# Cross-attention and mixture-of-experts kernel: matmul fillers in the last batch, a split scatter, a final sum in eight parts, and adjacent tokens per partition

## The chip, the core and the metric

The kernel runs on one core of one Trainium2 chip. The metric is the device time of one execution in microseconds, as the median of several runs. TensorE's clock has two levels here, 2.4 and 1.2 GHz; the profile gives the level as a granted share, 1.00 or 0.50.

## What is computed

Two residual layers over `x` of shape (8, 256, 128): a cross-attention to a context of 512 rows and to the 256 latent rows themselves, and a mixture of eight experts of which each token takes two.

```python
def _layernorm(x, axis=-1, eps=1e-05): ...
# attention: per batch b (8), m = 256 latents, n = 512 context rows, 2 heads of 64
xn = layernorm(ctx, ln_x_g, ln_x_b); ln = layernorm(_layernorm(x), ln_l_g, ln_l_b)
q = ln @ Wq.T
kv = jnp.concatenate([xn @ Wkv.T, ln @ Wlkv.T], axis=1)          # 768 keys
qn = rmsnorm(q, qn_g) * SCALE; kn = rmsnorm(k, kn_g)
attn = softmax(where(mask, qn @ kn.T, -max))
x = x + (attn @ v) @ Wo.T + bo
# experts: xs = _layernorm(x), 8 experts, hidden size 342, 2 per token
dist = sqrt(maximum(|xs|^2 + |c|^2 - 2 xs @ centroid.T, 1e-12))
w, sel = top_k(dist, 2); w = softmax(w)
for e in range(8):
    h = silu(xs @ Wg[e] + bg[e]) * (xs @ W1[e] + b1[e])
    out += we[:, e] * (h @ W2[e] + b2[e])
x = x + out
```

## The kernel before

**Attention stage.** The eight batches are pipelined over each other. `pe_body`, `dve_body`, `act_body` and `pool_body` (L1258, L840, L1054, L519) are the programs of the engines for one batch b; inside, batch b's attention goes in four units u (two tiles of 128 latents by two heads). One unit is `pe_scores` (L1195, into the bank `S_ps`), `dve_max` on VectorE (L671), `act_exp` on ScalarE (L1020), `pe_pT` (six transposes into `Ta` and `Tb`, L1211 and L1215), `act_pT` (copies to SBUF) and `pe_pv` (L1225, into `O_ps`). Between the units of batch b stand the preparation of the next batch (`pe_prep`, banks `M0` and `M1`) and the tail of the batch before (`pe_post`, bank `X_ps`, steps 0 to 4: transpose of the attention's output, `Wo`, transpose of the normalised rows, distances to the centroids, and the count of each token's place in its expert's list). Each engine runs its program in the order in which it is written; waits are semaphores. For the last batch (b = 7, `last`) there is nothing left to prepare. Then `O_ps` stands alone with the tails of batches 6 and 7, and VectorE also computes the table (`dve_table`, `later` = 0) from the counts of the first six batches: which tile of rows belongs to which expert. The count behind the table is the matmul at L1263, which waits for `before_done`, set by `dve_place` (L745) of batch 5.

**Routing.** `pool_router`, `pool_weights` and `pool_scatter` (L463, L478, L489) on GpSimd turn a batch's distances into weights and write its rows with four indirect DMAs (L497) to `sorted_rows` in DRAM, sorted by expert.

**Expert stage.** 39 tiles of 128 rows. SyncE loads tile t from `sorted_rows` into slot t mod 8 of a ring (`load_tile`, L407, DMA at L411), when the result of tile t - 8 has left that slot (`y_out`). On TensorE tile t's program (L1381) is: transpose of tile t+1 (`xT_step`, L1336), the six gate and up matmuls of tile t (`gu_step`, L1345), the transposes of the hidden values of tile t-1 (`hT_step`, L1356), the output of tile t-2 (`y_step`, L1366 and L1367). GpSimd sends each finished tile to `results` by an indirect DMA (`send`, L586), in order of tiles. The tail of batch 7 runs inside tiles 0 to 8: `send(0)` is preceded by its `pool_rstd3`, `send(4)` by `pool_router`, `pool_weights` and the whole `pool_scatter` of batch 7. The first 17 tiles (`TAKEN`) hold rows of the first six batches only; tiles from 17 on wait for the second table and for all scatters. The expert's number of a tile is read on TensorE's sequencer: `group` (L1374) loads one packed number for eight tiles, and shifts take each expert out of it. At tile 17 (the head of a loop that runs twice) and at tile 33 two such numbers are loaded.

**The end.** After the last send has landed, SyncE reads `results` back in four parts of 5, 5, 4 and 2 token tiles (L426), VectorE (parts 0, 2, 3) and GpSimd (part 1) add the two results of each token and the residual (`add_results`, L341, adds at L345 and L347), and SyncE stores each part (L429).

**Layout.** Token t*128 + p of a batch lies in partition p at index t. A load of `x` thus moves pieces of 512 bytes, one of the context pieces of 384, one of `results` pieces of 1,024.

Of the kernel before, what the change touches and what calls it, by code (L numbers as in the profile page):

```python
# [92 lines left out]
def build(nc, a, out):  # L93
    with ExitStack() as ctx:
# [131 lines left out]
        PARTS = ((0, 5), (5, 5), (10, 4), (14, 2))  # L226
# [5 lines left out]
        out_sb = [t[:, 0:n * D].rearrange("p (t d) -> p t d", d=D) for t, (_, n) in zip((sm[0], sm[1], prob[0], prob[1]), PARTS)]  # L232
# [90 lines left out]
        y_back = [sem(f"y_back{i}") for i in range(4)]  # L323
        out_set = [sem(f"out_set{i}") for i in range(4)]
# [9 lines left out]
        res_v = results.rearrange("(t p k) d -> p t k d", p=P, k=TOP)  # L334
# [22 lines left out]
        def load_rows(sp, n):  # L357
            q = par(n)
            if not isinstance(n, int):
                held(sp, (cn_done, lin(n, 1, 1 - 2)),  # L360
                         (xz_done, lin(n, 1, 1 - 2)),
                         (xb_done, lin(n, 1, 1 - 2)))
            sp.dma_start(xs[q][:], x_v[:, bass.ds(lin(n, QT, 0), QT), :]).then_inc(rows_in[q], 16)
            sp.dma_start(cs[q][:], c_v[:, bass.ds(lin(n, CT, 0), CT), :]).then_inc(rows_in[q], 16)
# [9 lines left out]
        def tiles(eng, step):  # L374
# [7 lines left out]
            for t in range(TAKEN + LOOPS * RING, TILES):  # L382
                step(t)

        @block.sync
        def _(sp):
# [36 lines left out]
            for q in range(RING):  # L423
                sp.wait_ge(y_out[q], 16 * len(range(q, TILES, RING)))
            for j, (at, n) in enumerate(PARTS):
                sp.dma_start(y_in[j], res_v[:, at:at + n, :, :]).then_inc(y_back[j], 16)  # L426
            for j, (at, n) in enumerate(PARTS):
                sp.wait_ge(out_set[j], 2)
                sp.dma_start(out_v[:, at:at + n, :], out_sb[j]).then_inc(stored, 16)  # L429
# [106 lines left out]
        def _(p):  # L536
# [55 lines left out]
            add_results(p, nc.gpsimd, 1)  # L592
# [296 lines left out]
        def _(v):  # L889
# [89 lines left out]
            for j in (0, 2, 3):  # L979
                add_results(v, nc.vector, j)  # L980
# [105 lines left out]
        def _(s):  # L1086
# [68 lines left out]
            y_step(TILES - 1)  # L1155

# [100 lines left out]

        def pe_body(t_, b, first=False, last=False, ahead=True):  # L1258
            n, m, f = after(b, 1), after(b, -1), after(b, 2)
            pe_pT(t_, b, 0)  # L1260
            if last:
                t_.wait_ge(before_done, 2 * EARLY)
                nc.tensor.matmul(M0[:, 0:E], ones[:], before[:], start=True, stop=True).then_inc(counted, 1)  # L1263
            if not first:
                pe_post(t_, m, 0)
            pe_scores(t_, b, 1)
            pe_pv(t_, b, 0)
            if not last:
# [5 lines left out]
            if not first:  # L1274
                pe_post(t_, m, 1)
            if not last:
# [3 lines left out]
            pe_pv(t_, b, 2)  # L1280
            if not last:
# [12 lines left out]
            if not first:  # L1294
# [4 lines left out]

        def keep_busy(times):  # L1300

            for _ in range(times):
                nc.tensor.matmul(Ta[:, 0:3 * D], eye[:], wqkv_l[:], start=True, stop=True)

        @block.tensor
        def _(t_):
# [7 lines left out]
            keep_busy(3)  # L1314
            pe_prep(t_, 0, 6)
            keep_busy(2)
            pe_prep(t_, 0, 7)
            keep_busy(1)
# [55 lines left out]
            def group(g):  # L1374

                n = t_.value_load(group_at[0:1, bass.ds(lin(g, 1, 0), 1)], min_val=0, max_val=E ** RING - 1)
                return [(n >> (3 * k)) & (E - 1) for k in range(RING)]

            experts = {}

            def tile(t):  # L1381

                if isinstance(t, int):
                    if t == 0:
                        experts[0] = expert_of(0)
                    elif t < TAKEN and t % RING == 1:
                        experts.update(zip(range(t, t + RING), group(t // RING)))
                    elif t == TAKEN + LOOPS * RING:
# [73 lines left out]
```

## Time and profile before

| | us |
|---|---|
| median of 3 runs | 347.74 |
| lowest and highest | 346.87, 353.15 |
| the profiled execution's own time | 346.24 |
| its span, first to last instruction | 344.2 |
| attention stage, to the first transpose of the expert stage | 0 to 210.2 |
| expert stage, to the landing of the last result | 210.2 to 327.3 |
| final sum and stores, and the end of the program | 327.3 to 344.2 |

In the span TensorE's matmuls are busy 286.5 us (83%), VectorE 221.3 us (64%), GpSimd 173.8 us (50%), ScalarE 168.5 us (49%); the mean granted clock is 0.916. How to read it: an engine's share is a mean over stages, and what counts is what ends last in each; the 2 us between span and device time are around the program and not in the trace. Matmul durations double where the granted clock is 0.50.

### The profile page before, as it was taken

To read this page: it belongs to the slowest core of one execution; us is meant where nothing else is said; L and a number is where in the kernel's file an instruction comes from. 1 tells how busy PE (TensorE), PEld (TensorE's weight loads), DVE (VectorE), ACT (ScalarE), POOL (GpSimd) and SP (SyncE) were. 2 spreads that over 40 slices of the span, in tenths; PEclk is the share of its full clock that TensorE was granted. 3 is DMA by queue.
4 is the path that set the end of the run, shared out by engine and by line. 5 is a ranking of instruction groups with operands and counts; after the bars stand their busy time and mean duration, and the time that the engine had idled before them with its cause. 6 is when DMAs were issued, how large, how long until landed. Compare 5 with 4: busy or idle time off the path is not lost. (4 is left out here: it accounts for less than half of the span.)

```text
span 344.2 us, 6934 instructions
## 1 busy us (share of the span) xinstructions
PE 286.5 (83%) x1690; PEld 224.8 (65%) x1691; DVE 221.3 (64%) x723; ACT 168.5 (49%) x399; POOL 173.8 (50%) x243
## 2 busy tenths in 40 slices
PE   0879989999999999999998988988498989989300
PEld 0546667677677687676766768887487978978200
DVE  4358566895978968779465554868275656756123
ACT  0435657557475674664742424555155656655100
POOL 4780512667678575775736215547533433434312
PEclk9999999999999999999996565999699999999655
DMA  5930400405004032030210002111212121120083
GB/s 161 283 49 3 140 2 10 133 10 152 12 32 140 0 115 56 25 110 1 75 61 10 23 9 62 34 48 39 70 37 60 44 64 44 52 58 25 0 261 104
DMA packets 24027, 22.49 MB, mean 65 GB/s; under 512 B 7325, under 2 KB 20502, under 8 KB 24000
## 3 DMA queue, kind: packets, MB, share of 16 engines
q1 hardware_dynamic: 21344, 16.71, 17.2%
q0 software_dynamic: 2656, 5.47, 5.4%
q8 instruction: 12, 0.20, 0.3%
q14 instruction: 15, 0.12, 0.1%
HBM read 15.65 MB, written 6.80 MB: 65 GB/s over the span
## 5 line engine op out<-in xcount | busy, mean ns | idle before, releaser
L586 POOL DMA_INDIRECT results<-kvq x39 | 38.5, 988 | 57.1 <-DVE kvq L946 54.1
L1020 ACT ACTIVATE prob<-sm,negmax 128x768 f32<-128x768 f32 x32 | 30.0, 937 | 54.1 <-DVE negmax L671 54.1
L1225 PEld LDWEIGHTS O_ps<-kvq,pT 128*128 128x128 f32 x384 | 49.0, 204 | 8.9 <-issue 8.9
L1225 PE MATMUL O_ps<-kvq,pT 128*128 128x64 f32 x384 | 53.3, 292 | 0.0
L671 DVE CUSTOM_DVE_ANT_0 sm<-S_ps,mbias,nrq 128x768 f32<-128x768 f32 x32 | 32.4, 1013 | 23.5 <-PE S_ps L1203 12.7
L497 POOL DMA_INDIRECT sorted_rows<-rows_out,pos x32 | 32.3, 1009 | 14.5 <-POOL rows_out L487 7.2
L1202 PE MATMUL S_ps<-kT,qT 64*128 64x512 f32 x64 | 38.0, 675 | 1.1 <-DVE kT L641 0.2
L1366 PE MATMUL O_ps<-w_parts,hT_hi 115*128 x117 | 33.8, 357 | 6.2 <-DVE kvq L946 5.6
L1366 PEld LDWEIGHTS O_ps<-w_parts,hT_hi 115*128 115x128 f32 x117 | 22.6, 193 | 12.4 <-issue 11.5
L940 DVE TENSOR_TENSOR hT_lo<-M,hT_hi 114x384 fp32r<-114x384 f32 x39 | 21.7, 556 | 10.6 <-ACT hT_hi L1129 10.6
L512 POOL TENSOR_TENSOR rms<-ssf,neghalf 128x8 f32<-128x8 f32 x16 | 27.1, 1693 | 1.3
L1367 PE MATMUL O_ps<-w_parts,hT_lo 115*128 x117 | 26.5, 226 | 0.0
L1129 ACT CAST hT_hi<-M 114x384 fp32r<-114x384 f32 x39 | 18.7, 479 | 14.7 <-PE M L1356 14.7
L1136 ACT ACTIVATE kvq<-O_ps,kvq 128x128 f32<-128x128 f32 x39 | 14.3, 367 | 20.9 <-PE O_ps L1367 20.9
L928 DVE TENSOR_TENSOR xT_lo<-M,xT_hi 128x128 fp32r<-128x128 f32 x39 | 11.3, 289 | 20.6 <-ACT xT_hi L1117 20.2
L1203 PEld LDWEIGHTS S_ps<-kT,qT 64*128 64x128 f32 x64 | 12.6, 196 | 16.8 <-issue 16.8
L1367 PEld LDWEIGHTS O_ps<-w_parts,hT_lo 115*128 115x128 f32 x117 | 23.0, 197 | 0.0
L470 POOL TENSOR_TENSOR dist<-best,half_ 128x4 f32<-128x4 f32 x8 | 8.2, 1025 | 27.8 <-DVE best L732 27.8
L1123 ACT ACTIVATE pT<-S_ps 128x342 f32<-128x342 f32 x39 | 17.8, 458 | 8.3 <-PE S_ps L1345 6.6
L1027 ACT COPY pT<-Ta 128x384 f32<-128x384 f32 x32 | 15.5, 484 | 9.3 <-PE Ta L1211 9.2
L1336 PE MATMUL M<-eye,kvq 128*128 128x128 f32 x39 | 11.9, 306 | 9.6 <-DMA kvq<-sorted_rows 4.8
L1356 PE MATMUL M<-eye,prob 128*114 128x128 f32 x117 | 19.5, 276 | 0.6 <-DVE hT_lo L940 0.6
(193 smaller groups left out, 709.7 us busy)
## 6 DMA issues: line engine op xcount, KB each, us to landing
w_in<-in_w SPq DMA_DIRECT2D x8, 342.0 KB
w_last<-in_w_last SPq DMA_DIRECT2D x8, 342.0 KB
kvq<-sorted_rows SPq DMA_DIRECT2D x39, 65.0 KB, 1.9
cs<-in_ctx SPq DMA_DIRECT2D x8, 192.0 KB, 4.4
w_in<-in_w SPq DMA_DIRECT2D x8, 172.5 KB
kvq<-results SPq DMA_DIRECT2D x2, 640.0 KB, 5.3
sorted_rows<-pad_row POOLq DMA_DIRECT2D x8, 130.0 KB, 5.9
xs<-in_x SPq DMA_DIRECT2D x8, 128.0 KB, 3.6
```

Source lines behind the costliest of these rows:

```text
L497: nc.gpsimd.indirect_dma_start(out=sorted_rows[:, :], out_offset=bass.IndirectOffsetOnAxis(ap=pos[q][:, TOP * t + k:TOP * t + k + 1], axis=0),
L512: nc.gpsimd.tensor_tensor(rms[:, c0:c1], ssf[:, c0:c1], neghalf[:, 0:c1 - c0], ALU.pow).then_inc(rms_done, 1)
L586: nc.gpsimd.indirect_dma_start(out=results[:, :], out_offset=bass.IndirectOffsetOnAxis(ap=xt[q].bitcast(U32)[:, D + 1:ROW], axis=0), in_=y ...
L671: nc.vector.tensor_tensor_reduce(out=sm[q][:], in0=S_ps[:, 0:NK], in1=mbias[par(b)][:], scale=nrq[:, par(b), u:u + 1], scalar=3e38, op0=AL ...
L940: nc.vector.tensor_tensor(hT_lo[q][0:HP, :], HT_ps[0:HP, 0:HC * P], hT_hi[q][0:HP, :].bitcast(F32), ALU.subtract).then_inc(hT_lo_set, 1)
L1020: nc.scalar.activation(prob[q][:], sm[q][:], ACT.Exp, bias=negmax[:, q:q + 1], scale=-1.0, accum_out=den[:, u:u + 1]).then_inc(prob_ready, 1)
L1129: nc.scalar.copy(hT_hi[q][0:HP, :], HT_ps[0:HP, 0:HC * P]).then_inc(hT_hi_set, 1)
L1202: nc.tensor.matmul(S_ps[:, 0:M], qT[q][r, t * P:(t + 1) * P], kT[q][r, 0:M], start=True, stop=True)
L1225: ins = nc.tensor.matmul(O_ps[:, u * DH:(u + 1) * DH], pT[q][:, j * P:(j + 1) * P], kvq[par(b)][:, j, D + h * DH:D + (h + 1) * DH], start= ...
L1356: ins = nc.tensor.transpose(HT_ps[0:HP, c * P:(c + 1) * P], hid[q][:, c * HP:(c + 1) * HP], eye[:])
L1366: nc.tensor.matmul(Y_ps, hT_hi[q][:, c * P:(c + 1) * P], piece, start=(c == 0), stop=False)
L1367: ins = nc.tensor.matmul(Y_ps[:, 0:D], hT_lo[q][:, c * P:(c + 1) * P], piece[:, 0:D], start=False, stop=(c == HC - 1))
```

## The change

It does the following.

1. In the last batch and at its border, order and fillers on TensorE. `keep_busy` gets a bank as argument and moves up. Batch 6 ends with two fillers into `M1` (each a matmul of the identity with the 384 columns of `wqkv_l`, whose result nobody reads) in place of step 4 of batch 5's tail, which goes into batch 7 behind the transposes of unit 0. Step 0 of batch 6's tail moves from before the scores of unit 1 to behind `pe_pv` of unit 0, and a filler follows each of the first three `pe_pv`.
2. `pool_scatter` of batch 7 no longer runs whole ahead of `send(4)`: two of its four DMAs go ahead of `send(6)`, two ahead of `send(7)`.
3. The numbers of the experts are taken out of the packed number tile by tile (`member`), and not in one list.
4. The final sum has eight parts, one per batch (2 token tiles each). A function `finish` issues loads and stores: SyncE for the even parts, ScalarE for the odd ones. VectorE adds parts 0, 1, 3, 4, 6, 7, GpSimd 2 and 5.
5. Tokens p*2 and p*2+1 of a batch lie in partition p (context rows p*4 to p*4+3), in all loads and stores; the mask and the table of result slots are permuted on the host to match. The pieces become 1,024 bytes for `x` and `out`, 1,536 for the context, 2,048 for `results`.

```diff
-        PARTS = ((0, 5), (5, 5), (10, 4), (14, 2))
+        PARTS = tuple((QT * j, QT) for j in range(B))
...
-        x_v = a["x"].rearrange("(t p) d -> p t d", p=P)
-        c_v = a["ctx"].rearrange("(t p) d -> p t d", p=P)
-        out_v = out.rearrange("(t p) d -> p t d", p=P)
+        x_v = a["x"].rearrange("(b p t) d -> p b t d", p=P, t=QT)
+        c_v = a["ctx"].rearrange("(b p t) d -> p b t d", p=P, t=CT)
+        out_v = out.rearrange("(b p t) d -> p b t d", p=P, t=QT)
...
-        res_v = results.rearrange("(t p k) d -> p t k d", p=P, k=TOP)
+        res_v = results.rearrange("(b p t k) d -> p b (t k d)", p=P, t=QT, k=TOP)
...
+        def finish(eng, first):
+            for q in range(RING):
+                eng.wait_ge(y_out[q], 16 * len(range(q, TILES, RING)))
+            for j in range(first, B, 2):
+                eng.dma_start(y_in[j].rearrange("p (b t) k d -> p b (t k d)", t=QT), res_v[:, j:j + 1, :]).then_inc(y_back[j], 16)
+            for j in range(first, B, 2):
+                eng.wait_ge(out_set[j], 2)
+                eng.dma_start(out_v[:, j:j + 1, :, :].rearrange("p b t d -> p b (t d)"), out_sb[j].rearrange("p (b t) d -> p b (t d)", t=QT)).then_inc(stored, 16)
...
-                    pool_scatter(p, 7)
+                if t in (6, 7):
+                    pool_scatter(p, 7, (t - 6,))
...
-            add_results(p, nc.gpsimd, 1)
+            for j in (2, 5):
+                add_results(p, nc.gpsimd, j)
...
-            for j in (0, 2, 3):
+            for j in (0, 1, 3, 4, 6, 7):
                 add_results(v, nc.vector, j)
...
+        def keep_busy(bank_, times):
+
+            for _ in range(times):
+                nc.tensor.matmul(bank_[:, 0:3 * D], eye[:], wqkv_l[:], start=True, stop=True)
+
         def pe_body(t_, b, first=False, last=False, ahead=True):
             n, m, f = after(b, 1), after(b, -1), after(b, 2)
             pe_pT(t_, b, 0)
             if last:
+                pe_post(t_, after(m, -1), 4)
                 t_.wait_ge(before_done, 2 * EARLY)
                 nc.tensor.matmul(M0[:, 0:E], ones[:], before[:], start=True, stop=True).then_inc(counted, 1)
-            if not first:
+            elif not first:
                 pe_post(t_, m, 0)
             pe_scores(t_, b, 1)
             pe_pv(t_, b, 0)
+            if last:
+                pe_post(t_, m, 0)
+                keep_busy(M1, 1)
...
+            if last:
+                keep_busy(M1, 1)
...
+            if last:
+                keep_busy(M1, 1)
...
-            if not first:
+            if not first and (ahead or last):
                 pe_post(t_, m, 4)
...
+            elif not last:
+                keep_busy(M1, 2)
...
-                return [(n >> (3 * k)) & (E - 1) for k in range(RING)]
+                return t_.value_load(group_at[0:1, bass.ds(lin(g, 1, 0), 1)], min_val=0, max_val=E ** RING - 1)
+
+            def member(n, k):
+                return (n >> (3 * k)) & (E - 1)
...
+                elif (at - 1) % RING == 0:
+                    if at >= TAKEN:
+                        behind = group((t[0], GROUPS - 1, 1)) if at == TAKEN else group(GROUPS + LOOPS - 1)
+                        for k in (RING - 2, RING - 1):
+                            experts[at - RING + k] = member(behind, k)
+                    packed[0] = group(t // RING) if isinstance(t, int) else group((t[0], GROUPS, 1))
+                if at:
+                    experts[at] = member(packed[0], (at - 1) % RING)
```

## Rows read from the trace of the kernel before

**Rows 1.** The page's second part: granted clock, tenths, 40 slices of 8.6 us.
```profile
PEclk9999999999999999999996565999699999999655
```

**Rows 2.** Windows: length, busy us of PE, PEld, DVE, ACT, POOL, clock, DMA share, GB/s.
```profile
140.00:160.00 20.00, 19.50 (x123) 14.97 (x121) 15.64 (x54) 11.84 (x28) 13.21 (x19) 1.00 0.18 58
...
185.00:190.00 5.00, 5.00 (x15) 3.19 (x14) 1.10 (x3) 1.30 (x3) 3.33 (x6) 0.50 0.06 17
...
240.00:250.00 10.00, 5.19 (x29) 4.76 (x27) 3.18 (x13) 2.21 (x7) 5.02 (x6) 0.66 0.24 67
```

**Rows 3.** Windows of one microsecond, TensorE alone: busy us, granted clock, DMA.
```profile
182.00:183.00 1.00, 0.31 (x3) 1.00 0.00 0
```

**Rows 4.** Timeline of TensorE's matmuls: start, us, line, tiles [idle before <- releaser].
```profile
17.20 2.18 PE L1303 MATMUL Ta<-wqkv_l,eye 128*128 128x384 f32 x6
...
158.01 1.53 PE L1225 MATMUL O_ps<-kvq,pT 128*128 128x64 f32 x12
...
162.35 0.49 PE L1211 MATMUL Ta<-eye,prob 128*128 128x128 f32 x3
...
173.82 1.12 PE L1202 MATMUL S_ps<-kT,qT 64*128 64x512 f32 x2
...
183.40 0.62 PE L1211 MATMUL Ta<-eye,prob 128*128 128x128 f32 x3
...
185.13 2.07 PE L1202 MATMUL S_ps<-kT,qT 64*128 64x512 f32 x2
...
210.19 0.45 PE L1336 MATMUL M<-eye,kvq 128*128 128x128 f32 x1
...
245.41 0.47 PE L1336 MATMUL M<-eye,kvq 128*128 128x128 f32 x1 [4.81 <-DMA kvq<-sorted_rows]
```

**Rows 5.** Timeline of VectorE in batch 7: the maxima of units 1, 2, 3.
```profile
188.19 1.02 DVE L671 CUSTOM_DVE_ANT_0 sm<-S_ps,mbias,nrq 128x768 f32<-128x768 f32 x1 [3.11 <-PE S_ps L1203]
...
195.19 1.02 DVE L671 CUSTOM_DVE_ANT_0 sm<-S_ps,mbias,nrq 128x768 f32<-128x768 f32 x1 [1.55 <-PE S_ps L1203]
...
201.99 1.02 DVE L671 CUSTOM_DVE_ANT_0 sm<-S_ps,mbias,nrq 128x768 f32<-128x768 f32 x1 [1.77 <-issue]
```

**Rows 6.** Timeline of GpSimd: end of batch 7's weights, scatter's first DMA, send(4).
```profile
234.10 0.20 POOL L487 TENSOR_TENSOR rows_out<-egap,rows_out 128x2 f32<-128x2 f32 x1
235.20 1.10 POOL L497 DMA_INDIRECT sorted_rows<-rows_out,pos  x1 [0.89 <-POOL rows_out L487]
...
240.39 1.00 POOL L586 DMA_INDIRECT results<-kvq  x1 [0.30 <-issue]
```

**Rows 7.** The chain of waits after the stall: gate matmuls of tiles 14 and 15.
```profile
254.69 0.51 PE S_ps L1345 x3
...
256.99 0.57 PE S_ps L1345 x3
```

**Rows 8.** TensorE's sequencer at L1376, by source line: ns min/median/max.
```profile
L1376 PEldq FUSED_REGOPS  x10: 46/151/156, 212.4 to 302.8; - x10
L1376 PEldq TENSOR_LOAD <-group_at x8: 298/308/315, 212.0 to 302.4; - x8
```

**Rows 9.** The chain of waits: the read-back of the results, part 2's landing.
```profile
328.43 6.92 DMA kvq<-results
```

**Rows 10.** Windows of one microsecond in that read-back: busy us of DVE, clock, DMA share, GB/s.
```profile
331.00:332.00 1.00, 0.00 (x1) 0.50 1.09 368
```

**Rows 11.** Timeline of the adds: GpSimd's second of part 1, VectorE's of parts 2, 3.
```profile
335.51 1.93 POOL L347 TENSOR_TENSOR sm<-sm,xb 128x640 f32<-128x640 f32 x1
336.09 1.90 DVE L347 TENSOR_TENSOR prob<-prob,xb 128x512 f32<-128x512 f32 x1
...
338.36 0.43 DVE L347 TENSOR_TENSOR prob<-prob,xb 128x256 f32<-128x256 f32 x1
```

**Rows 12.** The page's sixth part: the last store, KB, median us from issue to landing.
```profile
out<-prob SPq DMA_DIRECT2D x1, 128.0 KB, 2.2
```

**Rows 13.** Timeline of VectorE at the start of the program.
```profile
3.69 0.49 DVE L600 BATCH_NORM_STATS2 stat<-xs 128x6 f32<-128x128 f32 x2 [1.24 <-DMA cs<-in_ctx]
```

More of the change, by code:

```diff
@@ L231, in build @@
             used[j % 2] += n * TOP * D
-        out_sb = [t[:, 0:n * D].rearrange("p (t d) -> p t d", d=D) for t, (_, n) in zip((sm[0], sm[1], prob[0], prob[1]), PARTS)]
+        out_sb = [t[:, k * QT * D:(k + 1) * QT * D].rearrange("p (t d) -> p t d", d=D) for t in (sm[0], sm[1], prob[0], prob[1]) for k in range(2)]
         S_ps = bank("S_ps", [P, 1024])
@@ L322, in build @@
         y_set = sem("y_set")
-        y_back = [sem(f"y_back{i}") for i in range(4)]
-        out_set = [sem(f"out_set{i}") for i in range(4)]
+        y_back = [sem(f"y_back{i}") for i in range(B)]
+        out_set = [sem(f"out_set{i}") for i in range(B)]
         stored = sem("stored")
         col = {n: cols[:, i:i + 1] for i, n in enumerate(COLS)}
-        x_v = a["x"].rearrange("(t p) d -> p t d", p=P)
-        c_v = a["ctx"].rearrange("(t p) d -> p t d", p=P)
-        out_v = out.rearrange("(t p) d -> p t d", p=P)
+        x_v = a["x"].rearrange("(b p t) d -> p b t d", p=P, t=QT)
+        c_v = a["ctx"].rearrange("(b p t) d -> p b t d", p=P, t=CT)
+        out_v = out.rearrange("(b p t) d -> p b t d", p=P, t=QT)
         w1_v = a["w1"].rearrange("p (e n) -> p e n", e=E)
@@ L421, in _ @@
             tiles(sp, load_tile)
[L423 to L429, printed above, removed]
+            finish(sp, 0)
             sp.wait_ge(stored, 16 * len(PARTS))
@@ L1298, in pe_body @@
                 pe_prep(t_, f, 3)
-        def keep_busy(times):
-            for _ in range(times):
-                nc.tensor.matmul(Ta[:, 0:3 * D], eye[:], wqkv_l[:], start=True, stop=True)
+            elif not last:
+                keep_busy(M1, 2)
         @block.tensor
@@ L1374, in group @@
             def group(g):
-                n = t_.value_load(group_at[0:1, bass.ds(lin(g, 1, 0), 1)], min_val=0, max_val=E ** RING - 1)
-                return [(n >> (3 * k)) & (E - 1) for k in range(RING)]
+                return t_.value_load(group_at[0:1, bass.ds(lin(g, 1, 0), 1)], min_val=0, max_val=E ** RING - 1)
+            def member(n, k):
+                return (n >> (3 * k)) & (E - 1)
             experts = {}
+            packed = [None]
             def tile(t):
[L1383 to L1388, printed above, removed]
-                        experts.update(zip(range(t - RING, t + RING), group(GROUPS + LOOPS - 1) + group(GROUPS + LOOPS)))
-                elif t[1] == TAKEN:
-                    experts.update(zip(range(TAKEN - RING, TAKEN), group((t[0], GROUPS - 1, 1))))
-                    experts.update(zip(range(TAKEN, TAKEN + RING), group((t[0], GROUPS, 1))))
-                at = t if isinstance(t, int) else t[1]
+                at = t if isinstance(t, int) else t[1]
+                if t == 0:
+                    experts[0] = expert_of(0)
+                elif (at - 1) % RING == 0:
[6 more added lines that the diff above has]
+                    experts[at] = member(packed[0], (at - 1) % RING)
                 if t != TILES - 1:
@@ L1430 @@
         "ctx": g["ctx_768"].reshape(B * M, C),
-        "mask": g["mask_BxS2_bk0"],
+        "mask": g["mask_BxS2_bk0"].reshape(B, P, CT).transpose(0, 2, 1).reshape(B, M),
         "wqkv_l": np.concatenate([xa["Wlkv"], xa["Wq"]]).T,
```

14 lines of the change are left out of this document (8 added, 6 removed).

## The prediction

> **What bounds the kernel now.** I read the page's slices first. The granted clock is full over the attention stage, then there are three low places: slices 22 to 26, one slice near 245 us, and the end [rows 1]. The windows say what TensorE does in them. In a normal batch it is busy 19.50 of 20 us at full clock; from 185 to 200 us it is just as busy (three windows of 5.00 of 5.00, one of them shown) at 0.50 [rows 2]. So it bounds both stretches, and in the second each matmul costs twice its time: the pair of 64x512 score matmuls takes 1.12 us in batch 6 and 2.07 in batch 7 [rows 4]. Ahead of the fall lies a microsecond in which it works 0.31 us [rows 3]: batch 6 has nothing to prepare at its end, and waits for the routing of batch 5.
>
> The timeline of TensorE gives the price of a batch from its first transposes of probabilities: 162.35 to 183.40 for batch 6, 21.05 us, which includes the preparation of batch 7; 183.40 to 210.19 for batch 7, 26.8 us, without any [rows 4]. The second low place is a stop of the expert stage: TensorE waits 4.81 us for the rows of tile 12 [rows 4], and the ten microseconds around hold 5.19 us of its work [rows 2]. GpSimd's timeline tells why. It computes batch 7's weights until 234.30, scatters from 235.20, and comes to send(4) at 240.39; tile 12's transpose starts 5.0 us after that, at 245.41, since it needs the slot of tile 4: result landed, SyncE's issue, rows landed [rows 4, 6]. The rest of the expert stage runs at one tile in 2.30 us [rows 7]. At the end nothing overlaps: read-back 6.92 us to the landing of its third part at 335.35, with the DMA engines full [rows 9, 10], the last adds, and a store of 2.2 us [rows 11, 12], then about 3 us of leaving the program.
>
> **Fillers and order in the last batch.** Three such filler calls early in the program take 2.18 us for six matmul records, about 0.7 us per call [rows 4]. The two at the end of batch 6 (1.3 us) start when its last `pe_pv` ends, at 182.3, and run to 183.6. What hides them is the wait for routing; without it they cost 1.3. The transposes of batch 7 follow at about 183.6 and not 183.40 [rows 4]. Then come two new waits. Step 4 of batch 5's tail now stands directly before the count, so TensorE waits for four small VectorE operations of `dve_place`, some 0.7 us. Behind this wait stand the scores of unit 1; they began at 185.13 [rows 4], and I get 185.3, no loss, because the tail of batch 6 no longer stands before them. The other wait is ScalarE's: `act_oT` stands ahead of `act_exp` of unit 1, and its releaser moves behind `pe_pv` of unit 0. At full clock scores (1.12 for 512 of 768 keys, so 1.5) and pv (1.5) end near 188.3 [rows 4], the exponential starts near 188.9 instead of 187.9: 1.0 us lost.
>
> What full clock gives. Bound from batch 6: 26.8 - 21.05 = 5.75 us if batch 7 runs like batch 6; it has less work on TensorE, but VectorE and ScalarE then set the pace, with the table between the maxima. Bound from VectorE: ahead of the maxima of units 1, 2 and 3 it idles 3.11, 1.55 and 1.77 us for scores [rows 5], together 6.4, which a faster TensorE can take away at most ahead of the last maximum; the 1.0 of ScalarE comes off: 5.4. Behind the last maximum the transposes, posts and pv of unit 3 halve, but the exponential, the copies and the distances between them do not; a filler, table and copies take the remainder. I take **5.6**, range 4 to 8.
>
> If the clock is still full when the expert stage starts, its first tiles gain too. They ran at half clock from 210.19 to about 214.5 [rows 1, 4], so at most 2.2 us, less the ScalarE and VectorE steps that the first tile waits for in a row: **1.4**. The tail of batch 6 on GpSimd moves up nearly as far and has no one waiting.
>
> Is the clock kept? It fell once the stretch with the idle microsecond was over [rows 3], and stayed low for 15 us in which TensorE was busy throughout [rows 2]. The Trainium skill, page "TensorE: Matmul & The Clock Gate", section on what is actually happening, says that the default is the half clock and that activity releases it. By its plain reading the fillers at the border would be all that is needed and those inside superfluous; the trace disagrees in that 5.00 of 5.00 us busy stand beside 0.50 there. The sum is the same by either. The fillers inside stand where TensorE waits for maximum and exponential (2.2 us against 1.5 us of pv), so at full clock they cost nothing beyond 0.2 us.
>
> **The scatter.** One indirect DMA occupies GpSimd 1.3 us (four from 235.20 to 240.39 [rows 6]). In the new order, in the old time base: send(4) takes the place of the scatter at 235.2, and tile 12's rows land at 240.2, when TensorE wants them (245.41 - 4.81 = 240.6): no wait. send(5) needs the result of tile 5, one tile later, about 237.3. Then two scatters, send(6), two scatters: send(6) at about 241.3, send(7) at 245.2. With 5.0 us each, the transposes of tiles 14 and 15 can run at 246.3 and 250.2. TensorE wants them at 245.6 and, after that wait, 248.7. So some 2 us of waiting stay, in two pieces. Tile 15 ran at 254.6 [rows 7]: gain **4.3**. It is at most 4.81 plus the half clock of some 3.5 us behind the stall (1.7), 6.5; at least 2.6, if the two pieces bring the clock down once more. Tile 17 and later wait for all scatters, which end 5 us later than before and still ahead of these loads.
>
> **The experts' numbers.** Nothing is removed. The sequencer shows eight loads of packed numbers with 10 register operations beside them [rows 8], not the 64 extractions of a list; these already happen at their uses. The two loads at the loop's head stay. **0**, range -0.3 to 0.3.
>
> **Adjacent tokens.** The loads of the attention stage are prefetched; only the first is waited for, by VectorE, 1.24 us [rows 13]. Fewer, longer pieces bring the context a little earlier: **0.2**, from 0 to 1.0.
>
> **The final sum.** 2 MB in pieces of 1,024 bytes went at 368 GB/s with the engines full [rows 10]. The fourth part, 256 KB, lands at that rate 0.7 us behind the third, near 336.1. Pieces twice as long should not be slower; 0 to 1.4 us are to be won, I take 0.8. The parts land in pairs, the last pair near 335.3. Behind it stand two adds of two parts on VectorE, 0.43 us each (the last one was 0.43 for 256 elements [rows 11]): 1.7, end at 337.0, against 338.79 now. GpSimd's parts, at 1.93 us for 640 elements [rows 11] about 0.8 per add, lie ahead. VectorE's add of 512 elements took 1.90 us beside it, about 1.1 more than 0.43 per 256 gives [rows 11], so I allow 0.4 to 1.1 of delay if part 5 comes late. Last store issued at 337.1, 2.2 to land [rows 12]. Gain **1.8**, range 0.3 to 2.8.
>
> Two rules of the Trainium skill speak against this part. "DMA: Bandwidth & Descriptors", section "Issuing engines are not separate DMA queues", says that a second issuer saves only the time of issuing; by it and by the full engines [rows 10] ScalarE's four issues bring nothing of their own, and the gain is all from the shorter last add. "SBUF — State Buffer", section "SBUF: two separate sides", says that the port pair that VectorE and GpSimd share is an exclusive lock; the add of 1.90 us agrees [rows 11]. With every GpSimd add in VectorE's way the sum for this part would be 0.7 and the whole 1.1 us longer.
>
> **Sum.** 5.6 + 1.4 + 4.3 + 0 + 0.2 + 1.8 = 13.3 us. The profiled execution took 346.2 us (span 344.2 and 2.0 around it): 332.9. The median shown is 1.5 above it; I add half of that: 333.7.
>
> **Rivals.**
> 1. *Clock held only in part.* It falls again inside batch 7 or at the start of the experts, where fillers and a wait for VectorE's table meet. For: the border of the two stages is a string of short waits. The last batch then gives 2 to 3 of 7.0, the whole 9: 338.
> 2. *The junction gains nothing.* The two new waits bring the clock down as before and the fillers run at half rate. Fillers cost 1.4 each inside the batch; three are 4.2, of which the waits at unit 1 hide about 1.5. Gain 4.3 + 0.2 + 1.8 - 2.7 = 3.6: 343.5, no measurable change. Against: the fillers at the border cover just the idle microsecond.
> 3. *The stall goes whole.* GpSimd is quicker between its DMAs than I put it, or tile 14 is wanted later: 6.5 for the scatter, and 2.8 for the end: 330.5.
> 4. *Slower than before.* Half clock from batch 6's end through the expert stage, because the fillers are not what the clock needs and the split scatter turns one stall into several idle pieces that keep it low. Price: a tile at half clock costs about 1 us more than 2.30 [rows 7]; the last batch costs 2.7 + the 1.0 of ScalarE. This outweighs the other parts (6.3) from the third tile at half clock on; with ten such tiles the time is about 354. Against: the clock came back by itself near 215 and 249, on expert tiles [rows 1].
> 5. *The final sum gives nothing*, the other parts as forecast: 335.5.
>
> **How the numbers follow.** Forecast 0.47, rival 1 0.17, rival 2 0.12, rival 3 0.11, rival 4 0.03, rival 5 0.10. The forecast is the likeliest case, 333.7. The range reaches to rival 3's side, 329.5, and to 339.0 behind rival 1; outside are rivals 2 and 4 and a little at either end. About 2% (6.9 us) is what a measurement of this kernel tells from no change, as the three runs lie 6 us apart. Faster needs less than 340.8: forecast, rivals 1, 3 and 5, 0.84. Within 2%: rival 2 and the edge of rival 1, 0.13. Slower: 0.03.
>
> **What would show it.** Junction right: granted clock 1.00 from 183 to the end of the last batch, first transpose of the experts near 204.6, TensorE's idle before the count matmul near 0.7. Wrong: 0.50 in those windows. Scatter right: the wait of L1336 for `sorted_rows` is 1 to 3 us, at tiles 14 and 15, and not 4.8 at tile 12; send(4) ahead of L497. Experts' numbers: L1376 still eight loads, with the stops at tiles 17, 25 and 33. End right: the last result landed to the end of the span shrinks from 16.9 to about 15.1 us; adds of 256 elements near 0.43 on VectorE. The prediction falls if the clock in batch 7 is low, or if full clock there brings under 4 us because VectorE's table sets the pace.

## The result, and the profile after

| us | before | changed |
|---|---|---|
| median of 4 runs each | 348.22 | 337.23 |
| lowest and highest | 346.87, 353.15 | 335.71, 340.26 |
| profiled execution | 346.24 | 335.71 |
| its span | 344.2 | 333.9 |

The changed kernel takes 0.970 of the time, 95% interval 0.963 to 0.978: faster. A second measurement gave 0.974 (0.968 to 0.980). The ratios leave disturbed runs out and the medians do not, so for this kernel, whose runs differ mainly in how long the clock was low, a ratio can lie nearer to 1 than the two medians do.

The page's second part, of the changed kernel, to be read beside [rows 1]:

```profile
PEclk9999999999999999999799996899999998999755
```

The broad low place in slices 22 to 26 is gone, and so is the one at 245 us. In their place are three single ones, near 160, 205 and 276 us.

To see what each is worth I cut both traces at the same events: the first transposes of batch 7, the first transpose of the expert stage, the gate matmuls of tile 2, those of tile 17, and SyncE's first read-back. The windows between them hold, in order: length, busy us of PE, PEld, DVE, ACT, POOL, granted clock, DMA share, GB/s. Before:

```profile
183.40:210.19 26.79, 25.53 (x107) 19.52 (x106) 13.53 (x59) 10.01 (x20) 9.09 (x15) 0.57 0.08 21
210.19:215.58 5.39, 4.52 (x28) 4.18 (x24) 2.37 (x11) 1.76 (x6) 3.58 (x7) 0.61 0.25 62
215.58:262.98 47.40, 38.17 (x260) 34.03 (x258) 30.96 (x104) 23.25 (x63) 23.98 (x29) 0.93 0.17 48
262.98:327.43 64.45, 54.18 (x366) 48.59 (x365) 36.97 (x91) 33.48 (x90) 24.55 (x25) 0.94 0.16 42
327.43:344.23 16.80, 0.00 (x0) 0.00 (x0) 5.01 (x6) 0.00 (x0) 3.46 (x2) 0.50 0.62 187
```

The same windows of the changed kernel:

```profile
183.60:204.85 21.25, 18.25 (x114) 13.21 (x113) 13.46 (x59) 9.52 (x20) 9.22 (x15) 0.97 0.07 20
204.85:210.78 5.93, 5.10 (x27) 4.71 (x25) 2.43 (x11) 1.75 (x6) 4.12 (x7) 0.54 0.32 74
210.78:253.32 42.54, 37.19 (x259) 32.74 (x258) 31.16 (x104) 23.41 (x63) 23.62 (x29) 1.00 0.19 54
253.32:318.58 65.26, 55.08 (x366) 49.73 (x365) 36.94 (x91) 33.55 (x90) 24.27 (x25) 0.93 0.15 41
318.58:333.87 15.29, 0.00 (x0) 0.00 (x0) 6.52 (x12) 0.00 (x0) 3.41 (x4) 0.50 0.56 206
```

From this the account of the 10.36 us of span:

| stage | before | changed | gain | forecast |
|---|---|---|---|---|
| up to batch 7 | 183.40 | 183.60 | -0.20 | 0.2 |
| batch 7 | 26.79 | 21.25 | 5.54 | 5.6 |
| first expert tiles | 5.39 | 5.93 | -0.54 | 1.4 |
| tiles 2 to 16 (the stall) | 47.40 | 42.54 | 4.86 | 4.3 |
| tile 17 to read-back | 64.45 | 65.26 | -0.81 | 0 |
| the end | 16.80 | 15.29 | 1.51 | 1.8 |

TensorE's timeline of the changed kernel (start, us, line, tiles, idle before), for batch 7 and the experts' start, against [rows 4]:

```profile
182.25 1.51 PE L1269 MATMUL M<-wqkv_l,eye 128*128 128x384 f32 x4
183.60 0.49 PE L1219 MATMUL Ta<-eye,prob 128*128 128x128 f32 x3
...
185.10 0.18 PE L1277 MATMUL M<-before,ones 128*128 128x8 bf16 x1 [0.57 <-DVE before L763]
185.21 1.12 PE L1210 MATMUL S_ps<-kT,qT 64*128 64x512 f32 x2
...
204.85 0.45 PE L1354 MATMUL M<-eye,kvq 128*128 128x128 f32 x1
206.14 0.45 PE L1354 MATMUL M<-eye,kvq 128*128 128x128 f32 x1 [0.83 <-DVE xT_lo L935]
```

The fillers run from 182.25, the score matmuls take 1.12 us where they took 2.07, and the experts begin at 204.85. But the first transpose there takes 0.45, as before: it runs at half clock. Two windows of TensorE show that the clock falls just ahead of it:

```profile
203.00:204.00 1.00, 1.00 (x9) 1.00 (x9) 0.80 (x7) 0.99 (x2) 0.65 (x1) 0.76 0.22 60
204.00:210.00 6.00, 5.17 (x25) 4.85 (x25) 2.27 (x12) 1.86 (x6) 4.34 (x8) 0.50 0.30 69
```

Ahead of the fall TensorE had waited for the last unit: the window from 200 to 203 us has 1.93 us of its work.

GpSimd's timeline shows the split scatter, L592 the sends and L502 the scatter's DMAs (send(4), send(5), two of the scatter, send(6), two more, send(7)); it answers to [rows 6]:

```profile
229.32 0.20 POOL L492 TENSOR_TENSOR rows_out<-egap,rows_out 128x2 f32<-128x2 f32 x1
230.09 1.10 POOL L592 DMA_INDIRECT results<-kvq  x1 [0.58 <-issue]
231.50 0.97 POOL L592 DMA_INDIRECT results<-kvq  x1 [0.30 <-issue]
232.77 0.95 POOL L502 DMA_INDIRECT sorted_rows<-rows_out,pos  x1 [0.30 <-issue]
...
235.30 0.99 POOL L592 DMA_INDIRECT results<-kvq  x1 [0.30 <-issue]
...
239.12 0.98 POOL L592 DMA_INDIRECT results<-kvq  x1 [0.31 <-issue]
```

And TensorE's timeline at the 15th and 16th transposes, tiles 14 and 15:

```profile
241.42 0.33 PE L1354 MATMUL M<-eye,kvq 128*128 128x128 f32 x1 [0.48 <-DMA kvq<-sorted_rows]
244.63 0.33 PE L1354 MATMUL M<-eye,kvq 128*128 128x128 f32 x1 [0.64 <-DMA kvq<-sorted_rows]
```

The 4.81 us at tile 12 [rows 4] have become 0.48 and 0.64, at the two tiles that the prediction named.

### The profile page after: what moved, and what is told of

Its sections match the earlier page's. It is cut to its first block, busy times and chain, and to the rows that moved or that the text cites. A ratio compares the mean times of both kernels' runs of the same rounds, so it can differ in the third digit from the quotient of the medians.

```text
span 333.9 us, 6973 instructions
## 1 busy us (share of the span) xinstructions
PE 281.5 (84%) x1700; PEld 220.3 (66%) x1701; DVE 223.0 (67%) x729; ACT 168.4 (50%) x399; POOL 173.6 (52%) x245
## 4 chain that ended last, share of the span: by engine, by line
PE 59%; DVE 12%; issue 10%; POOL 8%; DMA 4%; SPq 2%; ACT 2%; DVEq 0%; POOLq 0%; ACTq 0%
PE S_ps L1210 8%; PE O_ps L1233 8%; PE O_ps L1384 6%; PE S_ps L1363 5%; PE M L1189 4%; PE M L1183 4%; PE M L1374 3%; PE Ta L1219 3%; PE Tb L1223 3%; PE S_ps L1211 3%; PE Ta L1363 3%; PE Tb L1363 2%; POOL rms L517 2%; PE O_ps L1385 2%; POOL sorted_rows L566 2%
## 5 line engine op out<-in xcount | busy, mean ns | idle before, releaser
L592 POOL DMA_INDIRECT results<-kvq x39 | 38.3, 982 | 54.1 <-DVE kvq L953 51.8
L1233 PEld LDWEIGHTS O_ps<-kvq,pT 128*128 128x128 f32 x384 | 45.8, 193 | 8.6 <-issue 8.6
L1233 PE MATMUL O_ps<-kvq,pT 128*128 128x64 f32 x384 | 50.1, 281 | 0.2 <-ACT pT L1036 0.2
L502 POOL DMA_INDIRECT sorted_rows<-rows_out,pos x32 | 32.5, 1017 | 13.9 <-issue 7.3
L1210 PE MATMUL S_ps<-kT,qT 64*128 64x512 f32 x64 | 35.7, 637 | 1.1 <-DVE kT L648 0.2
L935 DVE TENSOR_TENSOR xT_lo<-M,xT_hi 128x128 fp32r<-128x128 f32 x39 | 11.3, 289 | 16.5 <-ACT xT_hi L1124 16.1
L514 POOL TENSOR_SCALAR ssf<-ss 128x8 f32<-128x8 f32 x16 | 5.3, 329 | 30.3 <-DVE ss L655 29.8
```

Source lines behind the costliest of these rows:

```text
L502: nc.gpsimd.indirect_dma_start(out=sorted_rows[:, :], out_offset=bass.IndirectOffsetOnAxis(ap=pos[q][:, TOP * t + k:TOP * t + k + 1], axis=0),
L592: nc.gpsimd.indirect_dma_start(out=results[:, :], out_offset=bass.IndirectOffsetOnAxis(ap=xt[q].bitcast(U32)[:, D + 1:ROW], axis=0), in_=y ...
L1210: nc.tensor.matmul(S_ps[:, 0:M], qT[q][r, t * P:(t + 1) * P], kT[q][r, 0:M], start=True, stop=True)
L1233: ins = nc.tensor.matmul(O_ps[:, u * DH:(u + 1) * DH], pT[q][:, j * P:(j + 1) * P], kvq[par(b)][:, j, D + h * DH:D + (h + 1) * DH], start= ...
```

## The experiments

Times are medians, and the total time of a kernel is compared with runs of the kernel before on the same chip. Stage windows are compared with the one trace of the kernel before, from the first measurement. Each trace is a single execution, and lines of code that are left out of an edit are marked by three dots.

### One part alone

The junction alone, part 1 of the change, in the kernel before:

```diff
+                pe_post(t_, after(m, -1), 4)
                 t_.wait_ge(before_done, 2 * EARLY)
...
+            elif not last:
+                keep_busy(M1, 2)
```

> The kernel before with part 1 alone (order and fillers of the last batch). Theory: full clock through the last batch gives 5.5 us there (first transpose of the experts near 204.9 and not 210.2), the first expert tiles give half a microsecond back, the stall at tile 12 stays at about 4.8 us: 5 us in all, ratio 0.985. Rival: the stall takes part of the gain back, because GpSimd's chain does not move up as far as TensorE's; then the stall grows to 6 us or more and the whole gives 3 us or less, ratio above 0.991.

Measured: 345.57 us against 342.15, ratio 1.011 (1.002 to 1.019). No gain, rather a small loss, and yet the part does its work inside batch 7. Its stage windows:

```profile
186.04:207.06 21.02, 18.07 (x115) 12.96 (x113) 13.30 (x58) 9.52 (x20) 7.02 (x10) 0.99 0.07 20
207.06:213.33 6.27, 5.50 (x26) 5.11 (x24) 2.59 (x11) 1.97 (x6) 4.31 (x8) 0.50 0.28 68
213.33:260.86 47.53, 38.99 (x258) 34.96 (x257) 30.95 (x103) 23.19 (x63) 23.90 (x29) 0.92 0.17 48
260.86:328.17 67.31, 57.09 (x365) 51.63 (x365) 36.94 (x91) 33.49 (x90) 24.55 (x25) 0.89 0.15 40
```

Batch 7 is 5.8 us shorter than before. It starts 2.6 us later, the experts' first tiles take 0.9 more, and tile 17 to the read-back 2.9 more at a mean clock of 0.89. Those three sum to 6.4. So the gain was there and went into clock falls outside the window of batch 7.

The later start has two such falls in it, of some 3.4 us each: one near 72 us, which part 1 does not touch, and one from 183.4 to 186.8, under the two fillers at the border. These then take 2.87 us where they take 1.51 in the changed kernel's trace:

```profile
183.37 2.87 PE L1261 MATMUL M<-wqkv_l,eye 128*128 128x384 f32 x4
```

So the border fillers do not hold the clock in every execution. Of the nine traces with them it fell there in three (this one, the one with fillers at the border only, and the one without GpSimd's adds). In all three it was back before the scores of unit 1, and the loss stands ahead of the window of batch 7. Whether part 1 makes falls elsewhere likelier is open: three of its four runs have a mean clock of 0.924, four of the seven of the kernel before 0.935 to 0.944, and only one run has a trace.

The split scatter alone, part 2:

```diff
-                    pool_scatter(p, 7)
+                if t in (6, 7):
+                    pool_scatter(p, 7, (t - 6,))
```

> The kernel before with part 2 alone (the split scatter). Theory: tile 12 does not wait, TensorE's waits for rows of sorted_rows sum to about 1 us at later tiles, the clock does not fall near 242; from the first transpose of the experts to tile 17 4.9 us less; ratio 0.986. Rival: the gain of this stretch in the changed kernel came from the earlier start of the stage; then alone it gives 3 us or less, ratio above 0.991.

Measured: 343.12 against 342.15, ratio 0.996 (0.987 to 1.006): no difference in the total. The third window, tiles 2 to 16, of its traced execution (345.27 us, the longest of the four):

```profile
215.40:260.25 44.85, 38.77 (x259) 34.59 (x257) 31.00 (x103) 23.23 (x63) 22.97 (x28) 0.95 0.17 49
```

2.55 us less than before, with 1.7 us of waiting for rows left, at one tile, and the clock at 0.95. In the whole change the same window has 42.54 at 1.00. The stall is repaired by this part, but only half of the 4.86 us shows while the clock is low for some 4 us of the window.

The final sum in eight parts with two issuers alone, part 4, on the old layout:

```diff
+        PARTS = tuple((QT * j, QT) for j in range(B))
...
+            finish(s, 1)
```

> The kernel before with part 4 alone: eight parts, two issuers, in the old layout, so pieces of 1,024 bytes are read and of 512 written. Theory: the read-back goes at the old 350 GB/s, which costs 0.5 to 0.7 us against the pieces of 2,048; the adds set the end; about 1 us less than before from the last landing of a result to the end (16.9 us), ratio 0.997. Rival: the pieces matter and the parts do not: no gain.

Measured: 347.80 (339.37 to 350.54), too spread for a ratio. The end takes 16.51 us, 0.3 less than before.

The layout alone, part 5, with four parts of four token tiles:

```diff
-        res_v = results.rearrange("(t p k) d -> p t k d", p=P, k=TOP)
+        res_v = results.rearrange("(b p t k) d -> p b (t k d)", p=P, t=QT, k=TOP)
```

> The kernel before with part 5 alone: adjacent tokens, long pieces, and four parts of four token tiles each in place of 5, 5, 4 and 2 (a part must hold whole batches). Theory: at the start at most 0.7 us, at the end the read-back is 0.5 us shorter, but the last part is twice as large, so its two adds cost 0.7 us more: no difference, ratio 0.997 to 1.001. Rival: the long pieces carry the gain at the end: 1.5 us less, ratio 0.995.

Measured: 346.07, ratio 1.014 (1.011 to 1.018), with batch 7 wholly at half clock (28.22 us). All four runs have a mean clock of 0.905 to 0.909, the kernel before 0.906 to 0.944 on this chip; why is open. The end:

```profile
328.96:344.23 15.27, 0.00 (x0) 0.00 (x0) 5.01 (x6) 0.00 (x0) 3.03 (x2) 0.50 0.59 206
```

15.27 us, the same as the whole change. That is not the price of the long pieces alone, because the four even parts also make GpSimd's part smaller and put it earlier: 512 elements per partition in place of 640, with four token tiles ahead of it in place of five. GpSimd's adds, whose end sets the end of the program (shown below), are here and before:

```profile
334.34 1.25 POOL L345 TENSOR_TENSOR sm<-kvq 128x512 f32<-128x512 f32 x1 [6.67 <-DMA kvq<-results]
335.68 1.78 POOL L347 TENSOR_TENSOR sm<-sm,xb 128x512 f32<-128x512 f32 x1
```

```profile
333.91 1.52 POOL L345 TENSOR_TENSOR sm<-kvq 128x640 f32<-128x640 f32 x1 [7.76 <-DMA kvq<-results]
```

They begin 5.4 us behind the read-back in place of 6.5, and take 3.1 in place of 3.5. The cleaner pair is the eight parts with short pieces against the whole change, which has the same parts and long pieces: 16.51 against 15.29. By these traces the layout gives 1.2 of the 1.5 us, the eight parts 0.3. In the read-back itself the changed kernel moves 404 GB/s in the window from 321 to 322 us, against 368 [rows 10].

None of the four parts alone shortens the total beyond its interval. What each is worth stands in its stage only.

### The change once more, and with parts undone

The changed kernel again:

> The changed kernel itself once more, beside the kernel before on this chip, since the time of both moves by up to 2% from run to run with the places where the clock drops. Theory: the gain is a matter of the stages (5.5 in batch 7, 4.9 to tile 17, 1.5 at the end) and returns as 10 to 12 us, ratio 0.965 to 0.972, with the mean clock near 0.95 against 0.91 to 0.94. Rival: a good part of the 11 us was the luck of the clock of the first chip; then the ratio is above 0.98.

Measured: 336.72 (332.21 to 341.64, 12 runs) against 346.76 (340.77 to 349.22, 17 runs), ratio 0.974 (0.968 to 0.980). Its first two stage windows:

```profile
184.68:205.49 20.81, 17.80 (x115) 12.68 (x113) 13.46 (x59) 9.51 (x20) 8.90 (x13) 1.00 0.07 20
205.49:211.77 6.28, 5.51 (x27) 5.11 (x24) 2.60 (x11) 1.97 (x6) 4.33 (x8) 0.50 0.35 72
```

The fall at the start of the experts comes back; the one near 276 us does not. Two others come, near 23 and 94 us, and batch 7 starts at 184.68.

No fillers in batch 7 or at its border, only the new order:

```diff
-                keep_busy(M1, 1)
...
-            elif not last:
-                keep_busy(M1, 2)
```

> The changed kernel without all five new fillers, its new order kept. Theory: the fillers are what keeps the clock; without them it falls at the border of batches 6 and 7 as before, batch 7 takes 26 to 28 us in place of 21.25, and the whole is 5 us slower than the changed kernel. Rival: the new order carries the gain; batch 7 stays under 23 us.

Fillers at the border only:

```diff
             pe_pv(t_, b, 0)
             if last:
                 pe_post(t_, m, 0)
-                keep_busy(M1, 1)
```

> The changed kernel with the two fillers at the end of batch 6 only, without the three inside batch 7. Theory: the clock lives past the border and falls one step later, in the waits for maximum and exponential; batch 7 takes 24 to 26 us. Rival: the border is the only weak place; the clock stays full and batch 7 takes 21.0 us, 0.2 less than with the inner fillers.

Measured: 340.69 (ratio 0.987, 0.978 to 0.997) and 341.50 (0.989, 0.979 to 1.000). Batch 7 without fillers, then with those at the border only:

```profile
183.92:213.28 29.36, 26.14 (x107) 20.09 (x108) 14.09 (x62) 9.84 (x20) 9.49 (x16) 0.56 0.07 19
```

```profile
184.99:212.12 27.13, 23.91 (x108) 18.65 (x107) 13.35 (x58) 9.74 (x20) 7.66 (x12) 0.63 0.07 20
```

Without fillers the new order costs time: 29.36 us at a clock of 0.56, against 28.21 and 28.22 in the old order with the clock at 0.50 throughout (the final-sum run and the layout run). TensorE waits 1.39 us for the exponential of unit 1 there, and not at all in the kernel before. That is about the 1.0 us of ScalarE's wait that the prediction set against the gain.

With the border fillers only, the clock is low under them, full from 186 to 189 us, and low again. The window from 190 to 200 us, in that kernel and in the junction alone, whose border fillers also ran at half clock but which has the fillers inside:

```profile
190.00:200.00 10.00, 8.61 (x31) 6.19 (x31) 4.87 (x21) 4.27 (x9) 1.98 (x3) 0.50 0.06 20
```

```profile
190.00:200.00 10.00, 8.76 (x50) 5.90 (x50) 6.61 (x27) 5.01 (x11) 2.88 (x3) 1.00 0.08 27
```

Only those inside, at the waits for maximum and exponential, keep it full: the 5.9 us between 27.13 and 21.25 hang on them. The totals agree, as both kernels take 4.0 and 4.8 us more than the changed one on this chip. The Trainium skill, page "TensorE: Matmul & The Clock Gate", section "What's actually happening", says that activity releases the throttle. Held against these windows, activity at one place does not last for the stage: it has to be kept up.

Part 3 undone, the experts' numbers in one list again:

```diff
-            packed = [None]
...
+                        experts.update(zip(range(t, t + RING), group(t // RING)))
```

> The changed kernel with the experts' numbers taken out as in the kernel before (the list). Theory: part 3 does nothing; the same sequence on TensorE, the stops of 1.2, 1.5 and 1.0 us at tiles 17, 25 and 33 unchanged, tile 17 to the read-back 64.5 to 65.3 us as in the changed kernel apart from falls of the clock. Rival: the list costs registers or steps; a tile near the group's head takes 0.2 us or more longer.

Measured: one run, 334.75, all stages within 0.5 us of the changed kernel's (tiles 2 to 16 in 42.38, tile 17 to read-back in 65.25). Part 3 does nothing that shows. As the prediction had it, the sequencer of the changed kernel still loads eight packed numbers.

### What is left on the table

Two fillers more, one in the last unit of batch 7 and one behind the first transpose of the experts:

```diff
                 pe_post(t_, m, 2)
+            if last:
+                keep_busy(M1, 1)
...
             xT_step(0)
+            keep_busy(M0, 1)
```

> The changed kernel with two fillers more, behind step 2 of batch 6's tail in batch 7 and behind the first transpose of the experts, both where TensorE waits (0.46 and 0.83 us). Theory: the fall at 203.5 goes, from the first transpose of the experts to the gate matmuls of tile 2 it takes 4.2 us in place of 5.93, the whole is 1.5 us faster than the changed kernel. Rival: the waits of VectorE and ScalarE set this stretch, the clock falls one step later; no gain, or 0.3 us lost.

Measured: 332.92 (332.50 to 335.67), ratio 0.972 (0.966 to 0.978), on the same chip as the repeated change with 336.72. The experts' first tiles:

```profile
204.18:208.57 4.39, 4.17 (x29) 3.16 (x26) 2.38 (x11) 1.76 (x6) 3.04 (x6) 1.00 0.27 63
```

4.39 us at full clock, 1.0 under the kernel before and 1.5 to 1.9 under the two profiles of the change. The clock is full from the start to 307 us in this trace, and the runs lie much closer together. The two ratios against the kernel before, 0.974 and 0.972, can't be told apart, so the gain over the change rests on the medians and on this stage. Of the 1.4 us that the forecast had here, 1.0 are to be had for two filler calls.

One issuer for the final sum: SyncE issues all eight parts.

```diff
-            finish(sp, 0)
+            finish(sp, 0, 1)
...
-            finish(s, 1)
```

> The changed kernel with all eight loads and stores of the final sum on SyncE. Theory: eight issues of 0.43 us go faster than the data (0.65 us per part at 400 GB/s), so the end stays at 15.3 us, within 0.3. Rival: the issues in a row delay the last part; the end takes 16 us or more.

Measured: 335.79 of two runs, the end 15.71 us, 0.4 over the change. GpSimd's last add ends 8.9 us behind the read-back in place of 8.5. The Trainium skill, page "DMA: Bandwidth & Descriptors", section "Issuing engines are not separate DMA queues", says that a second issuer saves the issuing time only, which is usually small; the 0.4 us agree with small.

No adds on GpSimd, all eight parts on VectorE:

```diff
-            for j in (2, 5):
-                add_results(p, nc.gpsimd, j)
...
+            for j in range(B):
```

> The changed kernel with all eight parts added on VectorE, none on GpSimd. Theory: beside GpSimd an add of 256 elements costs VectorE 0.83 to 0.94 us in place of 0.42, so GpSimd's two parts save nothing: the end is 15.1 to 15.4 us against 15.3. Rival: GpSimd's help is worth its two parts; the end takes 16.5 us.

Measured: 333.09 of two runs. The end takes 12.17 us, 3.1 less, where 15.1 to 15.4 was expected, or 16.5 by the rival. This run showed what bounds the end. The trace lists by source line what each engine does at L94, where it leaves the program: DRAIN is its last entry ahead of the closing semaphores, and SyncE's COMPARE_BRANCH stands behind its wait for all stores (ns min/median/max, first and last start). Before:

```profile
L94 POOLq DRAIN  x1: 8516/8516/8516, 335.5 to 335.5; - x1
...
L94 SPq COMPARE_BRANCH  x1: 38/38/38, 341.1 to 341.1; - x1
```

The changed kernel:

```profile
L94 POOLq DRAIN  x1: 7374/7374/7374, 326.3 to 326.3; - x1
...
L94 SPq COMPARE_BRANCH  x1: 38/38/38, 330.7 to 330.7; - x1
```

Without GpSimd's adds:

```profile
L94 POOLq DRAIN  x1: 7729/7729/7729, 317.3 to 317.3; - x1
...
L94 SPq COMPARE_BRANCH  x1: 38/38/38, 331.5 to 331.5; - x1
```

In the first two the stores have landed 3 us before the end, and what ends last is GpSimd's drain: 335.5 + 8.5 = 344.0 of a span of 344.2, and 326.3 + 7.4 = 333.7 of 333.9. It ends 6.6 us after GpSimd's last work, by its start and length: 337.44 for the add of [rows 11], 327.09 for the last one here,

```profile
326.30 0.79 POOL L347 TENSOR_TENSOR prob<-prob,xb 128x256 f32<-128x256 f32 x1
```

and, without the adds, 318.47 for the last send, so that it is over by 325.0 and the stores set the end for the first time, at 331.5 of 331.9.

The same experiment shows the other cost of GpSimd's adds. VectorE's adds of 256 elements, in the timeline of the changed kernel, while GpSimd adds and after it:

```profile
323.84 0.93 DVE L345 TENSOR_TENSOR sm<-kvq 128x256 f32<-128x256 f32 x1
324.81 0.83 DVE L347 TENSOR_TENSOR sm<-sm,xb 128x256 f32<-128x256 f32 x1
...
328.53 0.42 DVE L347 TENSOR_TENSOR prob<-prob,xb 128x256 f32<-128x256 f32 x1
```

0.83 to 0.94 us against 0.42; without GpSimd's adds all sixteen take 0.42. The Trainium skill, page "SBUF — State Buffer", section "SBUF: two separate sides", calls the shared port pair an exclusive lock, and the doubling agrees.

The best of what was learned: the two extra fillers, four more in the last tiles of the experts, and GpSimd with part 2 only, the earlier of its two adds:

```diff
-            for j in (2, 5):
+            for j in (2,):
...
             tiles(t_, tile)
+            keep_busy(M1, 1)
             hT_step(TILES - 1)
+            keep_busy(M1, 2)
             y_step(TILES - 2, experts[TILES - 2])
+            keep_busy(M1, 1)
             y_step(TILES - 1, experts[TILES - 1])
```

> The kernel with two fillers more at the border of the stages (y_more), and four further fillers in TensorE's waits of the last two tiles, and GpSimd adding part 2 only. Theory: the clock stays full to the last output, which makes tile 17 to the read-back 1.2 us shorter (64.8 to 63.6), and the adds at the end lose 0.3 us: 331.5, 1.4 less than y_more. Rival: the waits there are those of ScalarE and VectorE, fillers of 0.65 us overrun them; no gain, or a loss of 0.5.

Measured: 331.32 (330.33 to 333.44) against 346.57, ratio 0.973 (0.965 to 0.981); by the medians it is 15.2 us under the kernel before on the same chip, and the lowest median here. Its ratio is no lower than the 0.972 of the kernel with two fillers, which ran on another chip; that it is faster than that one rests on its stages. Its last two stage windows:

```profile
251.75:315.31 63.56, 55.70 (x374) 48.80 (x373) 36.97 (x91) 33.54 (x90) 24.30 (x25) 1.00 0.16 42
315.31:328.46 13.15, 0.00 (x0) 0.00 (x0) 6.49 (x14) 0.00 (x0) 1.50 (x2) 0.50 0.67 239
```

The fillers at the tail give 1.2 us on the 64.78 of the kernel with two fillers, and one GpSimd add less gives 2.1 at the end. These fillers with no GpSimd add at all were not run; from 13.15 and 12.17 I estimate another 1.0.

## Why the prediction was right, and where it was not

The forecast was 333.7 within 329.5 to 339.0, and faster. Measured: 337.23, faster. It is 3.5 us low, and the ledger says where: 1.9 at the first tiles, 0.8 behind tile 17, 0.3 at the end and 0.4 at the start, less 0.5 gained more at the stall, make 2.9 of span. The sum gave 332.9 for the profiled execution, which took 335.71; the rest is the median, which lies 1.5 above that execution where 0.8 were added.

- **Junction, 5.6: it was 5.54.** The clock was held to the last unit, the count's wait is 0.57 for 0.7, the scores of unit 1 start at 185.21 for 185.3, its exponential at 188.78 for 188.9, the first expert transpose at 204.85 for 204.6. The fillers inside cost nothing at full clock: behind each of them TensorE still waits for an exponential, 0.74, 0.55 and 0.43 us. That the two numbers agree to 0.1 is partly luck, since the last 1.3 us ran at half clock. Where the clock was full to the end, batch 7 takes 20.8, a gain of 6.0; and where it fell under the border fillers, 1.4 of it are lost ahead of the batch.
- **First tiles, 1.4: this step failed.** It said "if the clock is still full when the expert stage starts". It was not, in any trace with just these fillers: 0.54 and 0.50 in the two profiles of the change. Result -0.5. This is a part of rival 1 (the clock held only in part, at the start of the experts); the other part of it, a fall inside batch 7, did not come, except for the 1.3 us at its very end. The waits that should have been read stand in the trace before, behind the transposes of the last unit and behind the first transpose of the experts:

```profile
206.54 1.02 PE L1246 MATMUL X_ps<-router,xfT 128*128 128x8 f32 x4 [0.46 <-ACT xfT L1045]
...
211.51 0.45 PE L1336 MATMUL M<-eye,kvq 128*128 128x128 f32 x1 [0.87 <-DVE xT_lo L928]
```

  Part 1 has no filler at either, as its third stands ahead of that unit's transposes. Two fillers at these waits brought 1.0 us against the kernel before.
- **Scatter, 4.3: it was 4.86.** The mechanism is as told, to the tiles: send(4) first, waits at tiles 14 and 15 only. They were sized at some 2 us together and are 1.1, and they did not bring the clock down. Rival 3 took the stall whole, 6.5; it did not go that far.
- **Experts' numbers, 0: right**, by the run with the list.
- **Adjacent tokens, 0.2: nothing.** In the changed kernel the clock was low for 3.4 us near 160, and batch 7 starts 0.2 later. The layout run has no such fall and starts batch 7 at 183.39, against 183.40 before.
- **Final sum, 1.8: it was 1.5, for another reason.** The step that failed is "all from the shorter last add", and before it "about 3 us of leaving the program". VectorE's last add and the last store are not what ends last: the 16.8 and 15.3 us of the end are what GpSimd's last add sets, from 10.0 us behind the first read-back (327.43 to 337.44) to 8.5 (318.58 to 327.09), plus 6.6 to the end of the drain both times. The stores alone did land some 1.5 us earlier behind the read-back, 12.1 for 13.7, so the sum's size came out by way of a path that did not end last. That the eight parts alone gained 0.3 and the layout run 1.5 fits: in the first GpSimd's last add ends 9.7 us behind the read-back, in the second 8.5. Rival 5 (the end gives nothing) fell. The warning about the port pair was right on the mechanism and wrong on its main place: VectorE's slowed adds are ones that nobody waits for. On the path stand GpSimd's own: the first add of a part takes it 0.98 and 0.90 us beside VectorE, against 0.72 in the one-issuer run while VectorE is idle.
- **What no step had** is the third low place, 0.8 us near 276. It follows a stop of 1.5 us at the issue of tile 25's number (the expert's number is loaded there), which is in the kernel before as well, and in the repeated change; in both the clock held. That the stop is the cause is not shown.

The likeliest case as written had the clock full at the experts' start, and what came was between it and rival 1.

## What to carry to other kernels

Where an engine's clock follows its activity, a repair at one place is worth what it says only if the waits behind it are covered too; look for the next short waits in the same stage, and compare stages between the same events, since totals hide a gain of 5 us behind falls elsewhere. And read to the very end of the trace: the engine that leaves last, not the last store, may set the end, and then work is to be taken from that engine first.

## What the runs showed of the hardware

- **GpSimd leaves late.** Its drain ends 6.5 to 6.6 us after its last work in all 14 profiles, whether that work was an add or a send: 337.44 to 344.0 before, 327.09 to 333.7 changed, 321.67 to 328.3 in the best kernel. The same instruction takes 0.46 us on VectorE, and on ScalarE 0.40 in the kernel before and 0.15 in the changed one. What it does in that time is open; the profile lists it as a sequencer's row, so that no part of the page counts it as busy and the chain of what ended last stops at VectorE's add.
- **A run's time is its clock.** The 17 runs of the kernel before on one chip go from 340.77 us at a mean clock of 0.940 to 349.22 at 0.905; the 12 of the change from 332.21 at 0.965 to 341.64 at 0.930. Single falls come at other places in each execution: of some 3.4 us near 160 in one profile of the change, which cost 0.2 us, and near 276 in the same one and not in the other, with 0.8 us more in that stage; under the border fillers of the junction alone such a fall cost 1.4. What picks the place was not found. The kernel with two more fillers has five of its six runs within 0.8 us.
- **Busy at half clock does not bring it back at once.** In the kernel before, TensorE works 5.00 of 5.00 us from 185 to 190 and the clock stays at 0.50 [rows 2]; in two of the single-part runs it stayed there for the whole of batch 7, 28.2 us. Under the border fillers of three traces it came back within 4 us.
